# The last row's output projection and sums split by columns, and identity products before its last transposes

### What does this kernel compute?

```python
def attn_layer(x, Wqkv, qs, ksc, Wo):            # 16 heads of 64, window 32
    q, k, v = heads(x @ Wqkv)                    # l2norm, rotary, scales
    out = local_attention(q, k, v)               # each window sees itself and the one before
    return out.reshape(b, n, INNER) @ Wo         # INNER = 1024, back to 128

def ffn_layer(x, g, bln, W1, b1, W2, b2):
    xn = layernorm(x) * g + bln
    a, gate = jnp.split(xn @ W1 + b1, 2, -1)     # 341 columns each
    return a * gelu(gate) @ W2 + b2

# x: 4 rows of 512 tokens, 128 channels, float32
x = x + tanh(g_xattn) * cross_attention(layernorm(x), ctx)
y = layernorm(x)
for i in range(6):
    y = attn_layer(shift_tokens(y), ...) + y
    y = ffn_layer(shift_tokens(y), ...) + y
return x + tanh(g_ffn) * y
```

### What does the change do?

For the last row alone (`g == G - 1`), columns 0 to 255 of the output projection (the first two tiles) are computed one step sooner, into half of bank `S[0]`, and summed into `fT` by two operations of their own; the later `out_proj` and `add_y1` do columns 256 to 511. `turn_back` waits for both. Ahead of the last row's `turn_xn`, TensorE makes 22 products of the identity with itself into a bank that nobody reads any more. The stages of all other rows, and the loop, are as before.

```diff
+        def is_last(f):
+            return isinstance(f.g, int) and f.g == G - 1
...
+                def out_proj_early(f):
+                    if not is_last(f):
+                        return
+                    pe.wait_ge(less_max, 2 * G * UN)
+                    wait(pe, oT_set, Pos(f.g, 1), 2, 2)
+                    pe.wait_ge(wo_in, layer(f) * 16 + 16)
+                    for h in range(HP):
+                        last = pe.matmul(S[0][:, 2 * P:4 * P], wo[:, h, :], oT[:, h, 0:2 * P], start=(h == 0),
+                                         stop=(h == HP - 1))
+                    last.then_inc(early_done, 1)
+
                 def out_proj(f, k):
+                    cols = slice(2 * P, 4 * P) if is_last(f) else slice(0, 4 * P)
...
-                        last = pe.matmul(M[0][:, :], wo[:, h, :], oT[:, h, :], start=(h == 0), stop=(h == HP - 1))
+                        last = pe.matmul(M[0][:, cols], wo[:, h, :], oT[:, h, cols], start=(h == 0), stop=(h == HP - 1))
...
                 def turn_back(f):
...
+                    if is_last(f):
+                        pe.wait_ge(early_set, 2)
...
                 def turn_xn(e):
+                    if is_last(e):
+                        pe.wait_ge(oT_set, 2 * G * UN)
+                        for _ in range(22):
+                            pe.matmul(O[0][:, 0:P], ident[:, :], ident[:, :], start=True, stop=True)
                     wait_row(pe, xn_set, e, UN, UN)
...
                 do_row(at, 12, ffn_gate, 1)
+                do_row(at, 8, out_proj_early)
                 do(at, 6, weigh)
...
+                def add_y1_early(f, k):
+                    if not is_last(f):
+                        return
+                    dve.wait_ge(early_done, 1)
+                    wait_row(dve, xst_set, f.back(UN), 2, 2)
+                    ch = slice(64 * k, 64 * k + 64)
+                    dve.tensor_tensor(fT[ch, k:k + 2 * P], S[0][ch, 2 * P:4 * P], xst[ch, row(f), k:k + 2 * P],
+                                      ALU.add).then_inc(early_set, 1)
...
                 def add_y1(f, k):
...
+                    if is_last(f):
+                        dve.tensor_tensor(fT[ch, k + 2 * P:k + N], M[0][ch, 2 * P:4 * P],
+                                          xst[ch, row(f), k + 2 * P:k + N], ALU.add).then_inc(fT_set, 1)
...
                 do(at, 3, row_max, 1)
+                do_row(at, 9, add_y1_early, 0)
+                do_row(at, 9, add_y1_early, 1)
                 do_row(at, 9, add_y1, 0)
```

More of the change, by code:

```diff
@@ L212, in build @@
         wo_done = sem("wo_done")
+        early_done, early_set = sem("early_done"), sem("early_set")
         fT_set = sem("fT_set")
@@ L1007, in add_y1 @@
                     ch = slice(64 * k, 64 * k + 64)
-                    dve.tensor_tensor(fT[ch, k:k + N], M[0][ch, :], xst[ch, bass.ds(row(f), 1), k:k + N].squeeze(1),
-                                      ALU.add).then_inc(fT_set, 1)
+                    if is_last(f):
+                        dve.tensor_tensor(fT[ch, k + 2 * P:k + N], M[0][ch, 2 * P:4 * P],
+                                          xst[ch, row(f), k + 2 * P:k + N], ALU.add).then_inc(fT_set, 1)
+                    else:
+                        dve.tensor_tensor(fT[ch, k:k + N], M[0][ch, :], xst[ch, bass.ds(row(f), 1), k:k + N].squeeze(1),
+                                          ALU.add).then_inc(fT_set, 1)
                 def stats(f, u):
```

### Where does the old version spend its time?

The page is one execution under the profiler, slowest core; times in us unless marked ns, Lnnn a source line. Parts: engine busy times, 40 slices in busy tenths (PEclk is TensorE's granted clock), DMA queues, the critical chain, the costliest instruction groups (busy, mean ns, idle before and its releaser), DMA issues.

```text
span 1630.3 us, 53811 instructions
## 1 busy us (share of the span) xinstructions
PE 1540.5 (94%) x19824; PEld 882.1 (54%) x19824; DVE 1440.5 (88%) x2555; ACT 1221.1 (75%) x1887; POOL 1138.5 (70%) x938
## 2 busy tenths in 40 slices
PE   6689999999999999999999999999999999999976
PEld 5245555555555555555555555555555555555543
DVE  5798999998999999999999999999999999999843
ACT  2487778778778788787787787787787887887840
POOL 7687777767767777677777677687777777777720
PEclk8899999999999999999999999999999999999998
DMA  4023333233323223332233333232342322433330
GB/s 144 15 43 76 60 69 55 52 57 74 76 60 61 47 53 75 68 82 44 55 55 61 80 75 58 45 58 57 66 93 48 58 52 49 86 68 58 55 58 28
DMA packets 230720, 100.93 MB, mean 62 GB/s; under 512 B 164606, under 2 KB 203644, under 8 KB 230652
## 3 DMA queue, kind: packets, MB, share of 16 engines
q1 hardware_dynamic: 230652, 100.03, 31.0%
HBM read 19.23 MB, written 2.10 MB: 13 GB/s over the span
## 4 chain that ended last, share of the span: by engine, by line
PE 43%; DVE 16%; issue 11%; POOL 5%; ACT 4%; DVEq 1%; SPq 0%; DMA 0%; POOLq 0%; ACTq 0%
PE px L651 12%; PE px L665 6%; PE ps L686 6%; PE po L711 5%; PE px L671 4%; PE pm L759 4%; PE pm L768 3%; DVE t L977 3%; POOL t L1148 3%; DVE t L962 2%; PE pm L776 2%; POOL qkr L1155 2%; DVE ss L947 1%; DVE ssum L983 1%; DVE smax L930 1%
## 5 line engine op out<-in xcount | busy, mean ns | idle before, releaser
L1148 POOL TENSOR_TENSOR t<-t 128x1024 f32<-128x1024 f32 x192 | 452.6, 2362 | 113.9 <-DVE t L977 112.0
L1155 POOL TENSOR_TENSOR qkr<-t,rn 128x1024 f32<-128x1024 f32 x192 | 361.3, 1903 | 122.0 <-PE px L665 117.3
L651 PE MATMUL px<-wqkv,xstage 128*128 (+1 forms) x768 | 390.6, 626 | 13.2 <-DVE t L977 10.7
L497 ACT ACTIVATE sq<-px 128x512 f32<-128x512 f32 x384 | 226.5, 597 | 117.7 <-PE px L651 115.4
L962 DVE TENSOR_TENSOR t<-px,tab 128x512 f32<-128x512 f32 x384 | 262.7, 684 | 56.6 <-ACT sq L497 43.6
L977 DVE TENSOR_TENSOR t<-px,tab 128x512 f32<-128x512 f32 x384 | 261.7, 681 | 0.7
L665 PE MATMUL px<-ident,qkr 128*128 128x128 f32 x1536 | 220.2, 281 | 12.0 <-DVE t L977 10.5
L947 DVE TENSOR_REDUCE ss<-sq 128x16 f32<-128x1024 f32 x192 | 231.4, 1206 | 0.0
L651 PEld LDWEIGHTS px<-wqkv,xstage 128*128 128x128 f32 x768 | 124.8, 190 | 195.0 <-issue 119.6
L665 PEld LDWEIGHTS px<-ident,qkr 128*128 128x128 f32 x1536 | 168.0, 141 | 83.5 <-issue 31.0
L711 PE MATMUL po<-pT,vb 128*64 128x128 f32 x3072 | 196.4, 279 | 5.5 <-DMA pT<-pown 5.5
(11 more groups left out here) (126 smaller groups left out, 2061.8 us busy)
## 6 DMA issues: line engine op xcount, KB each, us to landing
pT<-pown SPq DMA_DIRECT2D x384, 64.0 KB
pT<-pbef SPq DMA_DIRECT2D x288, 64.0 KB
pE<-pbef SPq DMA_DIRECT2D x72, 256.0 KB, 4.0
wqkv<-in_L_ffn_Wqkv_dram SPq DMA_DIRECT2D x36, 256.0 KB, 3.9
vE<-vb SPq DMA_DIRECT2D x72, 128.0 KB, 2.6
xstage<-xst SPq DMA_DIRECT2D x96, 64.0 KB, 1.9
wo<-in_L_ffn_Wo_dram SPq DMA_DIRECT2D x6, 512.0 KB, 6.4
out_dram<-wqkv SPq DMA_DIRECT2D x8, 256.0 KB, 2.3
```

The lines of the kernel that those rows point to most:

```text
L497: act.activation(sq[:, c * 512:(c + 1) * 512], X[c % 2][:, :], ACT.Square).then_inc(squared, 1)
L651: pe.matmul(X[c % 2][:, :], xstage[:, p.u, :], w, start=True, stop=True).then_inc(qk_done, 1)
L1148: pool.tensor_tensor(t1[:, n.u % 2, ks], t1[:, n.u % 2, ks], t2[:, ks], ALU.add)\
L1155: pool.tensor_tensor(qkr[:, k * INNER:(k + 1) * INNER].rearrange("p (a d) -> p a d", d=DH), t1[:, n.u % 2, k * INNER:(k + 1) * INNER].rear ...
```

### How long did it take before?

| what | value |
|---|---|
| three runs | 1629.46, 1631.92 and 1632.27 us, median 1631.92 us |
| profiled execution, its own time | 1632.1 us |
| its span in the trace | 1630.3 us |
| TensorE (PE) busy | 1540.5 us, 94% |
| VectorE (DVE) busy | 1440.5 us, 88% |
| ScalarE (ACT) busy | 1221.1 us, 75% |
| GpSimd (POOL) busy | 1138.5 us, 70% |
| mean granted TensorE clock | 0.984 of full |

### What was predicted before the run?

In the last 55 us no engine is full and one chain, from weighing tile three to feed-forward, sets the end. Gains 4.05 - 1.1 = 2.95 us plus about 2.3, together 5.2: 1626.7 us, 8 in 10 between 1624.3 and 1629.8.

### Did it help?

Faster: a run takes 0.50% less time than it did.

| | before | changed |
|---|---|---|
| median of 8 runs each | 1632.19 us (1629.46 to 1635.49) | 1623.82 us (1620.69 to 1628.68) |
| ratio, 95% interval | | 0.9950 [0.9937, 0.9962] |
| profiled execution, its own time | 1632.1 us | 1624.97 us |
| its span | 1630.3 us | 1623.1 us |

The kernel got 8.4 us faster between these medians, 7.1 us between the two profiled executions, against 5.2 us forecast.

A forecast was written before the change was run, and what follows sets the result against it.

The forecast's parts named there:

- The shorter projection and sums: Last row's late projection has half the columns: about 3.45 of 7.03 us go, and 0.6 us of its two sums.
- The early projection ahead of tile three's weighing: Before tile three's weighing: starts at half clock, rises near 1581.3 us; weighing takes about 1.9 us, ends near 1585.5, not 1584.4.
- The identity products in the last long wait: Ahead of the transposes at 1611.71 us: 4.8 us of products fit the 5.39 us wait; fuller clock gives back about 2.3 us.
- the price of the early projection: Tile four's DMAs are issued when tile three's weighing ends, so its 1.1 us delay passes through, leaving 2.95 us of gain.

### Why the prediction missed its range

The forecast was 5.2 us faster, 1626.7 us between 1624.3 and 1629.8; measured were 1623.82 us and, in a second comparison, a ratio of 0.9968, which is 5.2 us. The main cause of the gain is shown: from one mark, a pair of feed-forward products 50 to 58 us ahead of the end, the rest took 57.55 and 56.53 us in two traces of the kernel before, and 50.34 and 50.07 us in two of the changed one. Of these 6.5 to 7.2 us (first trace against first, second against second), 3.9 come from the split of the last row's projection and its sums, and 2.4 to 2.6 from the clock that the identity products hold up. The remaining 0.1 to 0.7 lie ahead of the late projection, where two traces of the unchanged kernel differ by 1.0 us; they are not shown to be the change's. That the second comparison gives just the 5.2 us forecast is luck: its interval runs from 2.1 to 8.3 us, and behind the mark the gain was larger.

The shorter projection and sums, forecast at 4.05 us: right. The first half of the columns is projected early, the second half late. From the start of the last row's (late) projection to its second transposes, those of the normalised values, it took 14.98 or 14.99 us in all four traces with the whole projection, 11.04 in all four with the split one. That is 3.94 us: 3.41 in the projection (7.03 to 3.62), 0.53 in the sums (1.41 to 0.88).

The early projection ahead of tile three's weighing, forecast to start at half clock, to see it rise near 1581.3 us and to end that weighing 1.1 us later: right against the trace that the forecast was read from, and not against the others, as said below. It started at half, the clock rose between 1580 and 1581, the weighing (the products of the tile's probabilities with its values) took 1.97 us instead of 3.68 and ended 0.97 us later than in the first trace of the kernel before. With the early projection behind that weighing instead, the stretch up to the late projection was 1.0 us longer: TensorE then had 7.8 us of work between the weighings of tiles three and four, where otherwise 6.1 us pass and the DMAs set the pace. In front, part of the early work lies in a wait for a DMA.

The identity products in the last long wait, forecast to end before they are in the way and to give back 2.3 us: right, with 2.4 to 2.6. They took 5.18 us, where 4.8 was forecast, and ended 0.28 us ahead of the transposes. Behind those the rest took 16.00 to 16.09 us in all four traces with the products, one of them of a kernel with nothing else changed, and 18.5 to 19.0 in all four without; with the split alone TensorE stood at half clock there after a wait of 5.39 us. The Trainium skill, TensorE: Matmul & The Clock Gate, section "HAM oscillation — how this bites in real kernels", says that a long enough wait for data puts the matmuls behind it back on the slow clock; the traces agree, 1.11 us for four transposes behind the wait and 0.66 with the wait filled.

The step that failed is the price of the early projection: "so this 1.1 us goes through. Net of the split: 4.05 - 1.1 = 2.95 us". By it the late projection had to start 1.1 us later than the split alone would have it. From the mark to that start it took 23.98 and 23.02 us before and 23.30 and 22.94 us in the changed kernel: not 1.1 us longer but 0.7 and 0.1 us shorter. The delay did go through to the DMAs of tile four, whose weighing started 6.1 us behind the end of tile three's in seven of eight traces. But the price was read off a single trace of the kernel before, and two of its rows were not typical.

The first is what follows those DMAs, the weighing of tile four and the feed-forward output of the row before: 3.07 and 3.37 us in that trace, as the clock fell to half in the midst of the weighing, and 1.97 and 2.85 us in the changed kernel. These 1.62 us are the missing term of that comparison: 3.94 - 0.97 + 1.62 + 2.59 (the identity products' part between these two traces) is 7.2 us, the difference of the spans. They aren't all the change's own. The unchanged kernel weighed tile four in 1.97 us in a second execution, and so did the kernel with the identity products alone; one trace of three without early work had the fall there, none of five with it. The forecast took a stretch with a chance fall of the clock as a fixed one. Whether the early work makes that fall rarer stays open: in a kernel that computed the early projection without using it the weighing took 1.97 us, yet that kernel timed 1.0008 [0.9994, 1.0023] of the one before.

The second is the start of tile three's weighing, 7.96 us behind the mark in that trace and 8.46 to 8.65 in the three other traces without work ahead of it. So it ended 11.64 us behind the mark there, but 12.33 us in the second trace of the same kernel, against 12.25 to 12.61 with the early projection ahead: the delay is 1.0 us by the one trace and at most 0.3 by the other. Against the two traces without early work that weighed tile four at full clock, the early projection cost 0.5 us at most in the whole stretch, and not 1.1.

The Trainium skill, TensorE: Matmul & The Clock Gate, section "What's actually happening", says that the window by which the clock is judged doesn't restart with the kernel, so that one kernel ramps up at different points in different runs; the two traces of the kernel before agree in so far as one program had the half clock in different places.

The rest, 1.2 us between the 8.4 of the medians and the 7.2 of the traces, lies within the spread of the runs. The kernel before ranged from 1626.1 to 1638.9 us, and the mark alone from 1570.1 to 1578.5 over eight traces whose instructions up to there are the same. Its single sources weren't told apart: in one trace with a late mark the clock fell once between 250 and 300 us and once between 350 and 400, in the one with the earliest mark not at all there, and by estimate from the mean clock, 0.97, these falls make up about 3 us of the 7.15 between the two marks. The range given had no room for this.

The two parts, timed singly, don't reach what the whole does: the split alone gave 0.9989 [0.9975, 1.0002], the identity products alone 0.9991 [0.9976, 1.0006]. The traces add up better, 3.2 us and 2.6 us behind the mark against the second trace of before, 5.8 in sum for 6.2 to 6.5 together. The intervals of the two times reach to gains of 4.1 and 3.9 us, so the times don't speak against that sum, but alone they show neither part; the split into parts rests on the traces.

### What carries over to other kernels?

When an engine waits at the end of a chain, try work that can be done early in the wait ahead of the critical product, even if it overruns it a little: here 3.45 us of work (at full clock) cost 1 us or less and took 3.9 us off the end, because the clock rose during it and the critical product behind it ran at full clock. Where no such work is left, products that nobody reads can keep TensorE's clock up over the wait, worth 2.5 us of 18.5 here. They ended 0.28 us before the data came; what they cost when they overrun was not measured.

Before a row at half clock goes into a sum, ask whether it is there in a second execution. For changes of half a per cent, compare traces from a common mark; the difference of medians was 8.4 us once (8 runs each) and 5.7 us the other time (12 and 23 runs), for one and the same pair of kernels. And when a price is read as the difference to one trace, look whether what it is counted from, here the start of a product that waits for a DMA, is the same in a second one.

### What did the runs show of the hardware?

The granted clock is not the same at the same instruction in two executions of one program: the weighing of tile four ran in 3.07 and 1.97 us in the kernel before, and the mark lay 4.5 us apart. The same wait of 1.78 us stood ahead of that weighing in the kernel before, where the clock fell 0.7 us into it, and in the changed kernel, where it did not. Where the clock is the same and no DMA stands in between, a stretch is repeatable to hundredths: the one between late projection and second transposes was 11.04 us in four traces of three different kernels. And the DMAs that bring tile three's probabilities were not equally quick: the last group of them was issued 2.92 and 2.94 us behind the mark in the two traces of the kernel before, and the weighing that waits for them started at 7.96 us in one and at 8.65 in the other. From the end of tile three's weighing over tile four's DMAs to the start of tile four's weighing it was 6.10 to 6.13 us in seven traces.
